# A four-layer GNN kernel: setup reordered (destinations first, columns in parts of 112 and 13 rows), h times W in turns of eight blocks, nine turns inside the second slot

**Profiler page.** The page is one execution under the profiler, slowest core; times in us unless marked ns, Lnnn a source line. Parts: engine busy times, 40 slices in busy tenths (PEclk is TensorE's granted clock), DMA queues, the critical chain, the costliest instruction groups (busy, mean ns, idle before and its releaser), DMA issues.

```text
span 7710.3 us, 266564 instructions
## 1 busy us (share of the span) xinstructions
PE 6028.5 (78%) x100278; PEld 5348.7 (69%) x100279; DVE 4764.2 (62%) x7117; ACT 3984.2 (52%) x6935; POOL 4104.2 (53%) x4193
## 2 busy tenths in 40 slices
PE   4666666666666666666667599999969999999998
PEld 3455555555555555555555488888869999999998
DVE  3677777777777778777778899999940011110000
ACT  2566666665666666666666588888820000003333
POOL 0677777777777777777777388888810000000000
PEclk7777777877777888888778799999989999999999
DMA  6798898988888889898887599999978888889997
GB/s 190 233 260 255 253 259 252 268 252 256 250 259 255 263 253 268 250 269 254 260 248 211 177 317 317 315 317 317 315 230 264 265 281 276 277 252 202 204 203 166
DMA packets 1739250, 1968.83 MB, mean 255 GB/s; under 512 B 896197, under 2 KB 1403383, under 8 KB 1738055
## 3 DMA queue, kind: packets, MB, share of 16 engines
q1 hardware_dynamic: 1333896, 1343.53, 60.8%
q10 hardware_dynamic: 304534, 455.61, 18.8%
q0 software_dynamic: 100000, 158.60, 6.5%
HBM read 1258.29 MB, written 621.93 MB: 244 GB/s over the span
## 4 chain that ended last, share of the span: by engine, by line
PE 42%; issue 16%; DVE 12%; DMA 10%; ACT 8%; POOL 7%; ACTq 3%; SPq 1%; DVEq 1%; POOLq 0%
PE pG L2007 10%; DMA cA<-stg 7%; PE pT L1902 6%; POOL recB L1320 5%; ACT stg L2215 3%; PE pT L2007 3%; PE pG L2059 3%; PE pG L2046 2%; PE pR L2007 2%; PE pT L1906 2%; DVE msum L1688 2%; PE pG L1971 2%; DVE doh L1507 2%; ACT dfar L2182 2%; PE pG L1858 1%
## 5 line engine op out<-in xcount | busy, mean ns | idle before, releaser
L1320 POOL DMA_INDIRECT recB<-rec,qpos x3125 | 3063.1, 980 | 1192.5 <-issue 959.9
L1902 PE MATMUL pT<-soh,doh 128*128 128x128 bf16 x10600 | 1653.0, 256 | 881.1 <-ACT stg L2215 836.6
L2215 ACT CAST stg<-pT 128x512 fp8e4<-128x512 f32 x2650 | 1478.9, 585 | 593.8 <-PE pT L1902 489.7
L1902 PEld LDWEIGHTS pT<-soh,doh 128*128 128x128 bf16 x10600 | 983.9, 113 | 1054.7 <-ACT stg L2215 951.2
L1906 PE MATMUL pT<-car,qidb 128*128 128x256 fp8e4 x2597 | 870.4, 335 | 0.0
L1515 DVE TENSOR_REDUCE val<-pG 128x5 f32<-128x490 f32 x628 | 417.2, 664 | 615.1 <-PE pG L1869 614.6
L1971 PE MATMUL pG<-mpl,doh 128*128 128x144 bf16 x10388 | 763.9, 226 | 36.0 <-POOL mpl L1341 24.3
L1507 DVE TENSOR_TENSOR doh<-dm,pG 128x2560 bf16<-128x2560 bf16 x530 | 784.6, 1480 | 3.0 <-ACT dm L2280 2.5
L1507 DVE TENSOR_TENSOR doh<-smd,pG 128x2560 bf16<-128x2560 bf16 x530 | 783.8, 1479 | 0.0
L1971 PEld LDWEIGHTS pG<-mpl,doh 128*128 128x128 bf16 x10388 | 665.9, 96 | 65.5 <-POOL mpl L1341 49.0
L1338 POOL TENSOR_TENSOR mpl<-mpl 128x480 f32<-128x480 f32 x530 | 522.8, 986 | 285.9 <-ACT mpl L2305 283.8
(11 more groups left out here) (248 smaller groups left out, 14905.9 us busy)
## 6 DMA issues: line engine op xcount, KB each, us to landing
recB<-zt ACTq DMA_DIRECT2D x100, 2425.5 KB
brec<-recB SPq DMA_DIRECT2D x477, 495.0 KB
erec<-recB SPq DMA_DIRECT2D x477, 495.0 KB, 5.5
cl<-cA SPq DMA_DIRECT2D x80, 2560.0 KB, 10.8
cA<-stg ACTq DMA_DIRECT2D x530, 320.0 KB
cl<-cA SPq DMA_DIRECT2D x40, 2720.0 KB, 11.2
drow<-dlD SPq DMA_DIRECT2D x157, 640.0 KB
srowB<-srD SPq DMA_DIRECT2D x265, 320.0 KB, 5.8
```

The costliest lines, as they stand in the source:

```text
L1320: p.indirect_dma_start(recF, bass.IndirectOffsetOnAxis(ap=qpos[:, s, c:c + 1], axis=0), rec[:, s, c, :], None).then_inc(s_sc[s], 16)
L1902: ins = t.matmul(bank[:, h * 256 + b * 128:h * 256 + b * 128 + 128], doh[:, o, 2 * e + b, h * 128:(h + 1) * 128], soh[:, o, 2 * e + b, :], ...
L2215: a.copy(stg[:, o, :, e * 256:(e + 1) * 256], B8[6 + (g * 5 + e) % 2][:, :].rearrange("p (h x) -> p h x", h=2), saturate=False).then_inc(e ...
```

**Starting point.**

- median of three runs: 7716.86 us (7716.39 to 7742.96)
- profiled execution, its own time: 7712.2 us
- profiled execution, span of the trace: 7710.3 us
- TensorE busy: 6028.5 us (78%)
- VectorE busy: 4764.2 us (62%)
- ScalarE busy: 3984.2 us (52%)
- GpSimd busy: 4104.2 us (53%)
- mean granted TensorE clock: 0.87
- HBM read, written: 1258.29 MB, 621.93 MB

**Reference program.**

```python
h = jnp.maximum(_layernorm(x, axis=-1), 0.0)
# layer 0: edge_row = src, edge_col = dst
msgs = edge_weight[:, None] * h[dst]
x = x + jax.ops.segment_sum(msgs, src, num_segments=12500) @ weight + bias
h = jnp.maximum(_layernorm(x, axis=-1), 0.0)
# layer 1
m = jax.nn.relu(h[src] + edge_attr_48)
x = x + (1.0 + eps[0]) * h + jax.ops.segment_sum(m, dst, num_segments=12500)
h = jnp.maximum(_layernorm(x, axis=-1), 0.0)
x = x + _L2_gnn_ref(src, dst, h)      # two rounds of a degree-normalised sum
h = jnp.maximum(_layernorm(x, axis=-1), 0.0)
x = x + _L3_gnn_ref(h, (src, dst))    # one more
```

**Change tried.** Each column is loaded as two DMAs, of 112 and 13 rows. Destinations are turned first, by VectorE, then sources by ScalarE and weights by VectorE, with turns 0 to 2 between them. The scale of the layer norm is applied after the product instead of before it: TensorE turns the centred x, ScalarE applies relu while it evicts, and VectorE multiplies by the reciprocal root. Each turn has its own pieces and its own store to `hT`. Turns 0 to 3 are done by the time the first slots run; the other nine, the range checks of the indices and the clearing of `qa` are put into slot (1,1), between its ranking and its buckets. The zero fills of `cA` (now half as large each) move to the slots of chunk 51, that of `part` to slot (52,0). SyncE prefills two chunks of `recB` instead of three; ScalarE does the third in slot (1,0). Some buffers get other places.

```diff
+        PRE = 4
+        PARTS = [(0, 112), (112, ER)]
+
+        def slot_stored(eng, m):
+
+            if m == 4:
+                eng.wait_ge(q_ld[0], 48)
+            elif m > 4:
+                eng.wait_ge(q_ld[1], 32 + (m - 4) * 16)
...
+            def turned(m):
+
+                j0, nj = TURN[m]
+                P, P_u, sc, sc_u = sqP[:, m % 2, 0:nj, :], sqP_u[:, m % 2, 0:nj, :], qh3[:, j0:j0 + nj, :], qh_u[:, j0:j0 + nj, :]
+                v.wait_ge(t_mm, m + 1)
+                if m >= 2:
+                    v.wait_ge(t_sq, 4 + 2 * (m - 2) + 1)
+                v.tensor_tensor(P, B8[6 + m % 2][:, 0:nj * D].rearrange("p (j d) -> p j d", d=D),
+                                bc(qst[:, 4, j0:j0 + nj], D), ALU.mult).then_inc(t_ad, 1)
+                v.wait_ge(t_ad, m + 1)
+                nch(v.tensor_tensor(sc, P, P_u, ALU.subtract))
+                nch.mark(f"res0{m}")
+                slot_stored(v, m)
+                nch(v.tensor_tensor(px0[:, m % 4, 0:nj, 2, :], sc, sc_u, ALU.subtract))
+                nch.mark(f"pcs0{m}")
...
+            def columns_in(r, n):
+                a_, c0, w = trounds[r]
+                o = (dstF, srcF, wN)[a_][:, OFF:OFF + NT].rearrange("p (t c) -> p c t", c=25)[:, c0:c0 + w, :]
+                v.wait_ge(q_tr, n)
+                v.tensor_copy(o, B8[r % 7 % 4][:, 0:w * ER].rearrange("p (c t) -> p c t", t=ER)).then_inc(q_ev, 1)
...
+            ch.put(v.memset(car[:, :, :], 0.0))
+            v.wait_ge(q_ld[1], 32)
             ch(v.tensor_copy(tdf[0:ER, 0:EC], tdi[0:ER, 0:EC]))
             ch.mark("cast_d")
-            summed(0, 0, (sqa[:, :, :], sqb))
-            v.wait_ge(q_ld[0], 16)
-            ch(v.tensor_copy(tsf[0:ER, 0:EC], tsi[0:ER, 0:EC]))
-            ch.mark("cast_s")
-            scaled(0, 0, 0)
-            scaled(0, 1, 0)
-
-            def ends(a):
-
-                ch.put(v.memset(a[:, OFF + NT:NC0], 0.0))
-                ch.put(v.tensor_copy(a[:, 0:OFF], a[:, OFF:OFF + 1].to_broadcast([128, OFF])))
-
-            v.wait_ge(q_ev, 14)
-            ends(srcF)
+            for r in range(7):
+                columns_in(r, r + 1)
+            v.wait_ge(q_ev, 7)
             ends(dstF)
...
+            v.wait_ge(q_ld[3], 96)
+            centre(0, 0, qx3, qst)
+            centre(0, 1, qx3, qst)
...
+            v.wait_ge(q_ld[0], 32)
+            ch(v.tensor_copy(tsf[0:ER, 0:EC], tsi[0:ER, 0:EC]))
+            ch.mark("cast_s")
+            summed(0, 0, (sqa[:, :, :], sqb))
+            v.wait_ge(t_sq, 4)
+            nch(v.reciprocal(qst[:, 4, :], qst[:, 3, :]))
+            nch.mark("inv0")
+            turned(0)
...
-            for b in range(2):
-                v.wait_ge(t_ad, (7, len(TURN))[b])
-                rests(0, b, px0, sqP, sqP_u, qh3, qh_u)
...
+            turned(1)
+            for r in range(14, 21):
+                columns_in(r, r + 6)
             v.wait_ge(q_ev, NR + 5)
             ends(wN)
-            v.wait_ge(t_sq, 8)
+            turned(2)
...
-            ch.put(v.memset(qa[:, :], 0.0))
-            ch.put(v.memset(car[:, :, :], 0.0))
-            v.wait_ge(q_st, 64)
...
+            def range_checked():
+
+                slots = dlK[:, 2 * SB:NK * CT].rearrange("p (k t) -> p k t", t=SB)
+                n = 3 * NK - 2
+                ch.put(v.tensor_reduce(ext[:, 0, 0:n], slots, AX.X, ALU.max))
+                ch.put(v.tensor_reduce(ext[:, 1, 0:n], slots, AX.X, ALU.min))
+                ch.settle()
+                ch.put(v.tensor_reduce(chk[:, 2:3], ext[:, 0, 0:n], AX.X, ALU.max))
+                ch.settle()
+                for k in range(2):
+                    ch(v.tensor_tensor(ext[:, k, 0:n], ext[:, k, 0:n], pcs[:, 2:3 * NK], ALU.subtract))
+                    ch(v.tensor_scalar(ext[:, k, 0:n], ext[:, k, 0:n], qp[:, :], None, ALU.add))
+                ch.put(v.tensor_reduce(chk[:, 0:1], ext[:, 0, 0:n], AX.X, ALU.max))
+                ch.put(v.tensor_reduce(chk[:, 1:2], ext[:, 1, 0:n], AX.X, ALU.min))
+                ch.put(v.tensor_reduce(chk[0:1, 3:4], gap[:, 0, 0:NK - 1], AX.X, ALU.min))
+                ch.put(v.tensor_reduce(chk[0:1, 6:7], gap[:, 1, 0:NK - 1], AX.X, ALU.min))
+                ch.mark("ext")
+
+            def rest_of_turns():
+
+                range_checked()
+                for m in range(PRE, len(TURN)):
+                    turned(m)
+                v.wait_ge(t_sq, SQ1 - 1)
+                nch(v.memset(qa[:, :], 0.0))
+                v.wait_ge(q_ld[1], 32 + (len(TURN) - 1) * 16)
...
+            turned(3)
             make_hsm(0, 2)
...
+                late = known and (K, s) == (1, 1)
+                if late:
+                    highest(K, s, 1)
+                    weigh(K, s, 1)
+                    highest(K, s, 2)
+                    highest(K, s, 3)
+                    positions(K, s)
+                    make_hsm(*after(K, s))
+                    make_oha(*after(K, s, 2))
+                    rest_of_turns()
+                    for b, g in gs:
+                        columns(b, g)
+                        windows(b, g)
+                    return
...
+            t.wait_ge(e_q, qm["cast_d"])
+            for r in range(7):
+                columns(r, r - 3)
+            t.wait_ge(e_q, qm["nat"])
+            t.matmul(B8[3][:, 0:160], qonf[0:1, :], bs0[0:1, :], start=True, stop=True).then_inc(q_tr, 1)
             turn(0)
-            for m in range(len(TURN)):
-                if m + 1 < len(TURN):
-                    turn(m + 1)
+            t.wait_ge(e_q, qm["locs"])
+            t.wait_ge(q_ev, 8)
+            for r in range(4):
+                for q in range(min(8, 25 - r * 8)):
+                    k = r * 8 + q
+                    ins = t.transpose(B8[r][:, :].bitcast(BF16)[:, q * 128:(q + 1) * 128],
+                                      dlK[:, k * 128:(k + 1) * 128], qidb[:, :])
+                ins.then_inc(q_tr, 1)
+            turn(1)
+            weigh(0)
+            t.wait_ge(e_q, qm["cast_s"])
+            for r in range(7):
+                columns(7 + r, 9 + r)
+            turn(2)
+            weigh(1)
+            t.wait_ge(q_ld[2], 32)
+            for r in range(7):
+                columns(14 + r, 19 + max(r - 3, 0))
+            for m in range(2, PRE):
+                turn(m + 1)
                 weigh(m)
-                if m == 3:
-                    t.wait_ge(e_q, qm["locs"])
-                    t.wait_ge(q_ev, 15)
-                    for r in range(4):
-                        for q in range(min(8, 25 - r * 8)):
-                            k = r * 8 + q
-                            ins = t.transpose(B8[r][:, :].bitcast(BF16)[:, q * 128:(q + 1) * 128],
-                                              dlK[:, k * 128:(k + 1) * 128], qidb[:, :])
-                        ins.then_inc(q_tr, 1)
-            t.wait_ge(q_ld[2], 16)
-            for r, (a, c0, w) in enumerate(trounds[14:21]):
-                columns(r, a, c0, w, 19 + max(r - 3, 0))
             t.wait_ge(q_ev, NR + 5)
+
+            def rest_of_turns():
+                for m in range(PRE, len(TURN)):
+                    if m + 1 < len(TURN):
+                        turn(m + 1)
+                    weigh(m)
+                t.wait_ge(t_ad, len(TURN))
...
+                if known and (K, s) == (1, 1):
+                    rank(K, s, 2)
+                    count(*after(K, s))
+                    rank(K, s, 3)
+                    early(*after(K, s))
+                    rest_of_turns()
+                    for b, g in gs:
+                        bucket(b, g)
+                    return
...
-            a.dma_start(tsi[0:ER, 0:EC], src.rearrange("(p c) -> p c", p=ER)).then_inc(q_ld[0], 16)
-            a.dma_start(tw[0:ER, 0:EC], ew.rearrange("(p c) -> p c", p=ER)).then_inc(q_ld[2], 16)
-
-            def columns(r, n, m, c0, w):
+            for lo, hi in PARTS:
+                a.dma_start(tsi[lo:hi, 0:EC], src.rearrange("(p c) -> p c", p=ER)[lo:hi]).then_inc(q_ld[0], 16)
+            for lo, hi in PARTS:
+                a.dma_start(tw[lo:hi, 0:EC], ew.rearrange("(p c) -> p c", p=ER)[lo:hi]).then_inc(q_ld[2], 16)
...
-                    ins = a.copy(aT[0:D, m % 2, q // 4, 0:w], B8[4 + q // 4][0:D, 0:w])
+                    ins = a.activation(aT[0:D, m % 2, q // 4, 0:w], B8[4 + q // 4][0:D, 0:w], ACT.Relu)
...
+            def pieces(m):
 
                 j0, nj = TURN[m]
-                a.wait_ge(t_mm, m + 1)
-                a.copy(sqP[:, j0:j0 + nj, :], B8[6 + m % 2][:, 0:nj * D].rearrange("p (j d) -> p j d", d=D)).then_inc(t_ad, 1)
-
-            def first_pieces(b):
-                lo, hi = HALF[b]
-                a.wait_ge(t_ad, (7, len(TURN))[b])
-                upper_pieces(0, b, px0, sqP_u, qh_u)
-                a.wait_ge(e_qn, qn[f"pcs0{b}"])
-                hold(a, t_sq, 6 + 2 * b)
-                a.dma_start(hT[lo * 128:hi * 128, :].rearrange("(j p) c -> p j c", p=128),
```

(218 more changed lines are left out.)

61 lines of the change are left out of this document (17 added, 44 removed).

**Effect.** The edit cost 2.1% of the run time.

The changed kernel takes 7893.44 us (median of 8 runs, 7878.45 to 7915.19), the kernel before, run beside it, 7735.22 us (8 runs, 7716.39 to 7755.0). The ratio is 1.0207, 95% interval 1.0187 to 1.0228: slower by about 2%. The profiled execution of the changed kernel has a span of 7906.8 us.

What follows compares the result with a forecast made beforehand. The prediction took GpSimd's chain of scatters to bound the first stage: 114 us from an earlier start, less 50 us for a gap and 2 us for late fills, gives 62 us gained, so 7655 us, range 7620 to 7695 us.

Steps and rivals of the forecast that it cites:

- GpSimd's chain of scatters paces the first stage: First main stage: 3125 indirect scatters at 1.29 us each set the pace; only the first start and later gaps count.
- The earlier start: Setup before the first scatter: first scatter at 102 us instead of 216.35 us, 114 us earlier.
- x: Input loading in the setup: with 112-row loads, x at about 25 us; VectorE had waited for it until 43.99 us.
- the setup's last mark: End of the setup, from added durations of casts, column sets, index arithmetic and three turns: 82 us instead of 165.
- The nine turns in the second slot: Slot (1,1): turns at 5.41 us each take 45 us, leaving a gap of about 50 us in GpSimd's chain.
- The zero fills moved to the stage's end: End of the first stage: the late fills compete with other traffic and cost 2 us.
- The sum of 62 us: Whole kernel: 114 us gained, less 50 us for the gap and 2 us for the fills.
- The strongest way to no gain: Setup bound by VectorE, ending near 130 us; gap 75 us, late fills 10 us; about 7715 us.

**Why the prediction missed, and what was right in it.**

The main cause: the change put 33 more instructions ahead of ScalarE's loop, and this moved the loop's code to a place where the engine stands a second time in every chunk for its next instructions, 12 instructions behind the loop's head, for 5.7 us. It was the main reason why a chunk of the first stage took 82.6 us instead of 77.4. The kernel before, given 33 more instructions on ScalarE and nothing else, went from 7701.26 to 7875.24 us (ratio 1.0225). The changed kernel, given 40 more and nothing else, took 7640.06 us (0.9927) instead of its 1.0207.

Point by point:

1. GpSimd's chain of scatters paces the first stage. Right as a start, but taken as the only limit, and this is the step that failed. The prediction counted the chain's start, one gap in it and the fills at its end, and left every chunk at its old length without a reason. In the kernel before, the positions of a chunk's first slot (which VectorE computes and GpSimd's scatter reads) were ready 4.3 us before their scatter on average over chunks 2 to 48. In 13 of these 47 chunks it was about 1.53 us, which is the least seen anywhere, so that there the scatter already waited for them. So a loop over ScalarE, TensorE and VectorE was nearly as long as GpSimd's. In the changed kernel it is 1.53 us in all 47: the scatter always goes out as soon as the positions are there, and GpSimd idles 5.5 us ahead of it on average instead of 0.7. The waits that grew show the likely way there: ScalarE's 5.7 us delay its evictions (TensorE's wait for the tile `stg` grew from 836.6 to 1059.0 us) and so the ranking (VectorE's wait for TensorE ahead of `val` from 614.6 to 850.8 us). Not all of it is accounted for: the same stop put into the kernel before (5.37 us) lengthened its chunk by 3.5 us, the stop of 5.74 us here by 5.2, and why is open.
2. The earlier start. The first scatter was put at 102 us and came at 119.16; 114 us of gain were expected and 97 came. x was put at 25 us, while VectorE got it at 38.18 (43.99 before), and the setup's last mark was put at 82 us and came at about 92.7. While loading, the DMA engines were as busy as was hoped from the 112-row loads (share 1.02 instead of 0.38 from 26 to 34 us); no run changed these loads alone.
3. The nine turns in the second slot. The period was right (5.41 forecast, 5.40 measured), the gap in GpSimd's chain was put at 50 us and is 40.04. This miss and that of point 2 partly cancel, which is luck: 64 us of lead were forecast behind the gap and 57.6 measured.
4. The zero fills moved to the stage's end were put at 2 us. Next to nothing is seen: the chain's last two chunks, in which they are issued, take 157.5 us before and 157.8 us in the changed kernel (157.7 to 159.4 with 87 or 40 more instructions), and from the last scatter's start to GpSimd's next work it is 110.4 us before and 110.1 us with 40 more.
5. The sum of 62 us. Where the second stop is absent the reordering gains nearly that: the ratio 0.9927 with 40 more instructions is 56 us of 7701, and the ratio 0.9932 with 87 more, where the stop at the head is kept as in the kernel before, is 52 us of 7696. The kernel as changed lost 158 us by the medians instead, so that about 215 us were lost beside the gain. In the two profiled executions, whose times lie 0.3% below (before) and 0.2% above (changed) those medians, it is 251 us over 51 chunks.
6. The strongest way to no gain was put as a longer setup, a wider gap and costly fills. None of them happened; no rival named anything that acts once in every chunk. Its sum is also wrong by the prediction's own terms: with the mark at 130 us and the first scatter 20 us later, as in the main sum, 66 us would be gained and 85 given back, which is about 7736 us and not 7715.

That a loop costs fetches is in the Trainium skill, "Runtime: NRT & Kernel Launch", section "Instruction fetch mechanics": a taken branch whose target is outside the window held forces a DMA fetch before execution goes on. By that rule the trace agrees: ScalarE stands 4.8 us at the head of its loop in the kernel before, with a packet on the instruction queue that begins 1.7 us before it goes on. The page also gives blocks of 16 KiB, or 256 instructions; here the packets are 8192 bytes and a shift of 128 instructions brought the same stops back, so for this engine the measurement decides.

What stays open: which rule the engine follows in keeping its code. If the code comes in stretches of 128 instructions, of which one begins 12 instructions behind the head of the changed kernel's loop, then the loop of 323 instructions was never fetched again where it touched three of them (two placements: 0 packets in 48 chunks), and fetched in every chunk where it touched four (five kernels, the one before and the changed one among them: 240 packets in 48 chunks). That agrees with every run, but no other loop length was tried.

**What to carry to other kernels.**

Before a change to a prologue is judged, look in the trace of both kernels for "issue" waits that come once for each pass of a loop, at the same instruction: a few added instructions ahead of a loop can move its code, and on an engine that is nearly on the path this outweighs the edit (here about 215 us lost against some 60 gained). If such a wait is new, shift the loop by some dozens of harmless instructions and time again before the edit is thrown away (here 40 and 87 more removed it, 128 more did not). A stage that seems to be paced by one engine needs its second loop measured too: the slack between "input ready" and "issued", here 4.3 us on average with 1.53 us as its floor, bounds how much another engine may lose for nothing.

**What was not expected of the hardware.**

- ScalarE's code came by DMA in packets of 8192 bytes. Where, counting in stretches of 128 instructions, a new one begins 12 instructions behind the loop's head, there was a second stop of 5.3 to 5.7 us in 48 of 48 chunks (three kernels); with it about 45 or 53 behind there was none, though the stop at the head was there (4.8 and 4.7 us).
- The same loop of 323 instructions runs with 240 packets in 48 chunks or with none, by its place alone; but to lose the stop at the head (4.8 us a chunk) was worth nothing in time (ratio 0.9999 for the kernel before with 90 more instructions), since GpSimd's chain then set the pace and ScalarE waited for its data.
- Of the five engines only ScalarE had such a stop in every chunk: in the changed kernel VectorE (175 instructions) went on 0.25 us behind its loop's branch, SyncE (181) after 0.23 us and GpSimd (83) after 0.17 us. TensorE's branch took 0.2 us in most chunks, but 5.4 to 7.9 us in 5 of 49 in the kernel before and 5.8 to 7.3 us in 11 of 49 in the changed one. Queue 8 carried exactly nine packets of 16384 bytes for each of these (45 and 99 in the loop). They do not explain the loss, as the changed kernel with 40 more instructions, the fastest of all, had 11 too.
